# Spike counts of a macaron block: one 512-column tile at a time, with four buffers behind the ReLU

### Which function is being tuned?

```python
def ffn(x):                                  # x: 2048 x 1024 per core, float32
    h = square(relu(x @ W_fc.T))             # 4096 wide
    y = h @ W_proj.T                         # 1024 wide
    # 5 steps: mem = 0.9*mem + y - (mem > 1);  spike = mem_new > 1
    return sum(spikes) / 5
x = x + 0.5 * ffn(layernorm(x))
x = x + attention(layernorm(x))              # 16 heads of 64, one shared k and v, causal
x = x + 0.5 * ffn(layernorm(x))
```

### What does the change do?

Spike counts are no longer made for two chunks side by side. Each of the eight chunks is done alone, with the function that did chunks 0 and 1 before, behind the squares of `fc` = 3, 7, ..., 31; before, two single chunks stood behind 3 and 7 and three pairs behind 11, 15 and 19. The ReLU writes into four `hh_t` buffers in turn and no longer two, so that it may run four squares ahead. The last block's counts are eight single chunks.

```diff
-        def emit_spike_pair(tb, dcA):
...
             for fc in range(FCN):
                 par = fc % 2
+                hp = fc % 4
...
                 P.wait("A", "t_g")
-                P.wait("A", "v_h", max(0, P.val("v_h") - 1))
-                P.emit("A", lambda E, par=par: E.activation(
-                    hh_t(par)[:], PB[par][:], AF.Relu), inc=("a_rl", 1))
+                P.wait("A", "v_h", max(0, P.val("v_h") - 3))
+                P.emit("A", lambda E, hp=hp: E.activation(
+                    hh_t(hp)[:], PB[hp % 2][:], AF.Relu), inc=("a_rl", 1))
                 P.wait("V", "a_rl")
-                P.emit("V", lambda E, par=par, fc=fc: E.tensor_mul(
-                    h_t(fc), hh_t(par)[:], hh_t(par)[:]), inc=("v_h", 1))
-                if tb > 0:
-                    if fc == 3:
-                        emit_spike(tb - 1, 0)
-                    elif fc == 7:
-                        emit_spike(tb - 1, 1)
-                    elif fc in (11, 15, 19):
-                        emit_spike_pair(tb - 1, 2 + 2 * ((fc - 11) // 4))
+                P.emit("V", lambda E, hp=hp, fc=fc: E.tensor_mul(
+                    h_t(fc), hh_t(hp)[:], hh_t(hp)[:]), inc=("v_h", 1))
+                if tb > 0 and fc % 4 == 3:
+                    emit_spike(tb - 1, fc // 4)
...
             if tb == NT - 1:
-                emit_spike(tb, 0)
-                emit_spike(tb, 1)
-                for dcA in (2, 4, 6):
-                    emit_spike_pair(tb, dcA)
+                for dc in range(DC):
+                    emit_spike(tb, dc)
```

### What did one profiled run look like?

One profiled execution on the slowest core, in us unless ns is written; L12 is line 12 of the kernel. 1 busy time (PEld: TensorE's weight loads), 2 busy tenths in 40 slices (PEclk: granted clock), 3 DMA queues, 4 the chain that ended last, 5 costly groups with the idle time before them and its releaser, 6 DMA issues.

```text
span 2250.7 us, 20726 instructions; the slowest of 8 cores (2222.5 to 2250.7 us)
## 1 busy us (share of the span) xinstructions
PE 1468.4 (65%) x6149; PEld 583.5 (26%) x6244; DVE 776.1 (34%) x1530; ACT 612.0 (27%) x1644; POOL 78.3 (3%) x151
## 2 busy tenths in 40 slices
PE   0296568989892456344544554555585998989993
PEld 0042223434340111111111111111231443434341
DVE  0330074361607544442221111111244316172615
ACT  0220021110202000246655765666112202020210
POOL 2001100000002000000000000000100000000000
PEclk9698789999996788755555555555696999999996
DMA  9808902203033010044555666666810031323121
GB/s 229 155 0 227 193 10 66 94 12 139 1 112 45 15 28 20 10 76 92 111 107 102 121 124 110 122 121 116 211 76 19 20 136 43 132 65 112 66 88 72
DMA packets 315789, 202.52 MB, mean 90 GB/s; under 512 B 288394, under 2 KB 288522, under 8 KB 304418
## 3 DMA queue, kind: packets, MB, share of 16 engines
q1 hardware_dynamic: 293586, 104.28, 22.1%
q0 software_dynamic: 20944, 88.52, 14.4%
q10 hardware_dynamic: 1152, 8.39, 1.2%
HBM read 125.76 MB, written 25.25 MB: 67 GB/s over the span
## 4 chain that ended last, share of the span: by engine, by line
PE 49%; DMA 16%; DVE 14%; ACT 10%; issue 5%; DVEq 4%; POOL 0%; SPq 0%; ACTq 0%; another core or an unknown queue 0%; POOLq 0%
PE pb L482 18%; PE pb L423 15%; ACT WB L801 9%; DMA WB<-WB 8%; PE pb L695 5%; DVEq L59 4%; DVE acc L361 3%; PE pb L852 3%; PE pb L578 2%; DMA Q<-wprojT 2%; DMA X<-xin 2%; PE pb L773 1%; DMA R_t<-r_d 1%; PE pb L717 1%; PE pb L234 1%
## 5 line engine op out<-in xcount | busy, mean ns | idle before, releaser
L423 PE MATMUL pb<-Q,WB 128*128 128x512 bf16 x2006 | 473.0, 395 | 135.3 <-DVE Q L398 59.5
L482 PE MATMUL pb<-HB,Q 128*128 128x512 bf16 x2008 | 451.9, 384 | 50.0 <-DMA Q<-wprojT 31.3
L801 ACT ACTIVATE WB<-pb,ncb 128x512 bf16<-128x512 f32 (+3 forms) x640 | 389.6, 643 | 243.4 <-PE pb L778 128.6
L429 ACT ACTIVATE Q<-pb 128x512 bf16<-128x512 f32 x256 | 150.9, 597 | 821.1 <-PE pb L423 715.5
L773 PE MATMUL pb<-WB,Q 64*128 64x512 bf16 (+3 forms) x320 | 152.9, 500 | 251.1 <-ACT WB L801 245.2
L423 PEld LDWEIGHTS pb<-Q,WB 128*128 128x128 bf16 x2048 | 204.3, 101 | 403.1 <-issue 185.2
L482 PEld LDWEIGHTS pb<-HB,Q 128*128 128x128 bf16 x2048 | 201.2, 99 | 300.7 <-issue 69.6
L432 DVE TENSOR_TENSOR HB<-Q 128x512 bf16<-128x512 bf16 x256 | 106.2, 425 | 246.6 <-ACT Q L429 240.7
L778 PE MATMUL pb<-WB,Q 64*128 64x512 bf16 (+3 forms) x320 | 158.4, 517 | 0.0
L695 PE MATMUL pb<-WB 128*64 128x512 bf16 x544 | 123.7, 629 | 43.3 <-DMA WB<-WB 43.2
L786 DVE TENSOR_TENSOR pb<-pb,tri 128x128 f32<-128x128 f32 x256 | 76.7, 300 | 206.8 <-PE pb L778 192.3
(11 more groups left out here) (93 smaller groups left out, 826.9 us busy)
## 6 DMA issues: line engine op xcount, KB each, us to landing
Q<-wp POOLq DMA_DIRECT2D x56, 1024.0 KB, 5.1
X<-xin SPq DMA_DIRECT2D x8, 1024.0 KB, 27.3
WB<-wfcT POOLq DMA_DIRECT2D x16, 512.0 KB, 51.5
Q<-wprojT POOLq DMA_DIRECT2D x32, 256.0 KB, 13.3
wp<-Q SPq DMA_DIRECT2D x8, 1024.0 KB, 8.8
wf<-WB ACTq DMA_DIRECT2D x8, 1024.0 KB, 17.2
WB<-wf POOLq DMA_DIRECT2D x8, 1024.0 KB, 18.3
xout<-X SPq DMA_DIRECT2D x32, 256.0 KB, 2.7
```

Of the source, the lines that this page charges most:

```text
L423: P.emit("T", lambda E, par=par, dc=dc, fc=fc: E.matmul(PB[par][:], wfc_t(dc, fc), xn_t(dc)[:], start=(dc == 0), stop=(dc == DC - 1)), inc ...
L429: P.emit("A", lambda E, par=par: E.activation(hh_t(par)[:], PB[par][:], AF.Relu), inc=("a_rl", 1))
L482: st=st, sp=sp: E.matmul(PB[dc][:], wpe_t(par, fcl, dc), h_t(fc), start=st, stop=sp), inc=mark)
L801: b=(bA, bB)[hl], pc=pc, g=g, po=po: E.activation(p2_t(par, pc, hl, N), PB[b][:, 0:N], AF.Exp, bias=ncb[:, pc:pc + 1], scale=1.0, accum_ou ...
```

### What were the times without the change?

| what | value |
|---|---|
| times of two runs | 2250.16 and 2331.78 us |
| the profiled execution | 2252.24 us, span of its slowest core 2250.7 us |
| busy: TensorE, VectorE, ScalarE | 65%, 34%, 27% of the span |
| the chain that ended last | TensorE 49%, DMA 16%, VectorE 14%, ScalarE 10% |
| hidden product, L423 | x2006 matmuls on record, mean 395 ns; idle before them 135.3 us |
| square, L432 | x256, mean 425 ns |
| one comparison, L361 / L364 / L339 | 0.69 / 0.68 / 0.69 us |

### Faster or slower?

Change in run time: -3.3%.

| kernel | profiled execution | ratio of times to the kernel before, 95% interval |
|---|---|---|
| before | 2252.24 us | 1 |
| changed | 2184.61 us | 0.9674 [0.9640, 0.9708] |

The change made the kernel faster by 3.3%; the median of its eleven runs is 2187.99 us. The ratios leave out executions in which one die ran at a lower clock than the other, three of these eleven; the other eight have a median of 2186.25 us. Between the two profiled executions lie 67.6 us, and the ratio gives 0.0326 x 2252 = 73 us. The median span of the eight cores went from 2242.1 to 2170.8 us, so the gain is one of all cores.

What follows compares the result with a forecast made beforehand. The prediction took TensorE to set the hidden phase's pace, held up by spike pairs. From 2252 us it took 51 for stops and 20 for clock, added 6 at the ends: 2187; it predicted 2188 us, range 2168 to 2238.

Steps and rivals of the forecast that it cites:

- the sum: The forecast's total: 2252 us, less 51 for stops and 20 for clock, plus 6 at the ends, giving 2187 us.
- The stops, 51 us: Hidden phases: TensorE stops in nine places in each ffn behind spike pairs, 26.3 + 24.4 = 50.7 us, expected to vanish.
- The clock, 20 us, as two falls in each of six blocks: After longer stops the clock falls for some 4 us, losing about 1.7 us each time; about 20 us in all.
- VectorE keeps up, barely: Hidden phase, changed kernel: 6.3 to 6.5 us of VectorE per four tiles, against 6.7 to 6.9 us of TensorE.
- In the hidden phase TensorE sets the pace: Hidden phase: TensorE is the pacing engine; VectorE is partly idle but holds it up where a spike pair blocks squares.
- with two buffers ScalarE can run only two tiles ahead: Hidden phase, kernel before: this short lead stops TensorE in nine places in each ffn, 50.7 us.
- four cover the singles: Hidden phase, changed kernel: four buffers cover a single count's block of 4.6 us, 2.7 tiles.
- Each ffn's end, 6 us lost: At each ffn's end six singles replace three pairs, adding 3 us, exposed twice: 6 us.
- The last count stays hidden: Hidden phase's end: the last count delays nothing, as bank 7 is wanted only after 28 matmuls, 6 us later.
- The strongest way to miss: First ffn gives its 36 us back as weight waits; VectorE's narrow margin returns half the second's: about 2240 us.

### Why was the prediction right?

The forecast was 2188 us; the median measured is 2187.99 us, and the ratio of 0.9674 means 73 us where the sum had 65. That the two times agree to the microsecond is luck: the sum began from one run of 2252 us, while the kernel before, measured again beside the experiments, had medians of 2254.8 and 2257.6 us, and the sum took off 8 us too little. The main cause was as forecast: VectorE's spike counts, before all those of two chunks side by side (a pair, 8.2 us in one piece), no longer hold up the hidden product. On core 3 the six hidden phases that have counts in them, each from its first matmul to the end of its last, took 409 us before and 335 us after, 74 us less. Of this, 51.5 us were TensorE's eighteen waits for the ReLU (none are left), some 19 us the stretches at a lower clock behind nine of them, and some 3.6 us the starts and ends of matmul runs that are now one run. The same sum over the other cores is 404 to 411 us before and 334 to 335 us after.

- **The stops, 51 us.** Right: 50.1 to 53.6 us on the eight cores before, none after.
- **The clock, 20 us, as two falls in each of six blocks.** The size was right and the count was not: on core 3 the clock fell behind nine of the eighteen stops, not twelve, and each fall lengthened the matmuls behind it by 1.5 to 2.9 us, 19 us in all. One block had a granted clock of 0.60 in the 4 us behind its first stop and 0.62 behind its third, and another fell only behind the third (0.67); the phases lasted 68.07 and 68.02 us. Where the clock fell behind the first stop, the second stop was 1.71 us, where it stayed full, 3.25 us. TensorE restarts when VectorE lets it, every 10.31 us, so a fall between two stops is paid out of the next stop. The two terms are not independent; their sum was right because the stops were added up as measured, already shortened by the falls before them.
- **VectorE keeps up, barely.** Right, with a little more room than the 6.3 to 6.5 us for a count and four squares allowed: they took 6.0 us, beside 6.93 us of TensorE for four tiles. After a single count of 4.5 us and the squares that have waited, VectorE stood idle 1.07 us for a ReLU before the next count, and the hidden phases run in one piece of 55.42 us.
- **"In the hidden phase TensorE sets the pace", "with two buffers ScalarE can run only two tiles ahead", and four cover the singles.** The look-ahead was right as a mechanism, but the step put too much on the buffers, and between the pairs TensorE did not set the pace. With the single counts and two buffers the kernel reached 0.9703 of the time before, against 0.9674 with four; with four buffers and the pairs left at their places it reached 0.9843. The spreading brings some 67 of the 73 us by itself, the buffers by themselves 35, and together the buffers add at most a few. The limit of the old order was first VectorE's load: a round of a pair and four squares takes 10.31 us with two buffers, waits for ReLUs among them, and 9.61 us with four, without such waits; TensorE's four tiles take 6.93. Four buffers took up part of this deficit and not all of it: the first of three stops shrank from 4.09 to 0.36 us, the next two stayed at 2.54 us each. Whether more than four would have taken up the rest no run shows. They might, since behind the third pair VectorE has nothing but squares to do and the deficit does not grow: the 5.4 us of stops that were left in a block are about the time of three tiles (an estimate from 6.93 us for four). The look-ahead counts as well: with the pairs eight tiles apart, so that VectorE had time to catch up, but only two buffers, the pairs still stopped TensorE, two of them for 3.8 to 4.2 us inside the phase and the third at its end, and that kernel reached 1.0129.
- **Each ffn's end, 6 us lost.** Right: six single counts from PSUM take 6 x 4.62 = 27.7 us where three pairs took 3 x 8.21 = 24.6, 3.1 us at each of two ends.
- **The last count stays hidden.** Right: the second product waits 1.53 us for the last square as before and then runs 55.41 us in one piece. It could have gone otherwise. With pairs behind tiles 11, 19 and 27 and four buffers, the last squares came late, the junction's wait rose to 4.23 us and the product began at a granted clock of 0.50 and took 58.49 us; that kernel stood at 0.9822. With the pairs behind 11, 17 and 23 it was 0.9711. A single behind tile 31 does no such harm because it follows the last square.
- **The strongest way to miss**, that the first ffn would give its gain back to waits for weights, did not come: TensorE's waits for weights in the first ffn were 33 us before and 31 us after, the mean of the eight cores.

Two general rules can be held against these runs. The Trainium skill (Perfetto Trace Analysis, Optimization Strategy) says that gaps which repeat on the engine that should be saturated can mean too few buffers. Here that was half of it: four buffers alone left two of three gaps. The same page (Optimizing Scalar/DVE Operations) says that breaking up instructions may let work be done sooner where an unsaturated VectorE makes bubbles on another engine. No instruction was broken up here, each one works on 128x512 before and after; what was broken up is the run of twelve operations of a pair, into two runs of six. With VectorE 34% busy, TensorE's 51 us of stops went, so the trace bears the thought out for the order of work and does not test it for instructions.

### What carries over to other kernels?

Where a side job shares an in-order engine with the job that feeds TensorE, compare both in the stretch where they meet, per tile, and not by the engine's share of the span: 9.61 us of VectorE beside 6.93 us of TensorE leave VectorE 2.7 us further behind in each round, and four buffers covered little more than the first of three. Spread the side job until it fits, keep its longest piece below what the buffers bridge (4.6 us cost some 6 us in all with two buffers, 8.2 us needed four), and put its last piece behind the last feeding operation, never just ahead of a phase that waits for it. Add up stops and the clock's falls from the whole phase rather than one by one, since one can hide in the other.

### What did the runs show that was not expected?

- In the kernel before, a stop of 3.25 us left the granted clock at 1.00 in one place and was followed by 0.62 and 0.67 in two others, on the same core. With four buffers and the pairs left at their places, the clock fell on core 3 behind four of eleven stops of 2.54 us and stayed at 1.00 behind the others. The length of a stop alone does not say whether the clock falls.
- Two independent counts side by side, with a drain behind every second operation, cost VectorE 8.21 / 12 = 0.68 us an operation; one alone, with a drain behind each, 4.62 / 6 = 0.77 us. Even so the slower form won, since it was spread: what it costs is hidden in the blocks and shows only at the two ends.
- A wait of 4.23 us at the junction cost more than its length: the second product behind it took 3.1 us longer.
